# Moving a patch load behind the turn of z and the spreading of the squared lengths in the DMA queue of a ViT layer

## The diff under test

In the steady turn `load(G, 0)` is issued behind `turn_z(F)` and `spread_x2(F)`, directly ahead of `turn_probs(A, 12)`; before, it was issued directly ahead of `turn_z(F)`. In the opening, `line_x2(second)` is issued behind two loads of the third image where it was ahead of them; those two loads still stand ahead of `turn_z(second)`. All else is as it was.

```diff
                 if Z is not None:
                     turn_sw(Z, 1)
+                if F is not None:
+                    turn_z(F)
+                    spread_x2(F)
                 if G is not None:
                     load(G, 0)
-                if F is not None:
-                    turn_z(F)
-                    spread_x2(F)
                 if A is not None:
                     turn_probs(A, 12)
                     turn_probs(A, 13)
...
                 load(second, 2)
                 load(second, 3)
-                line_x2(second)
                 load(third, 0)
                 load(third, 1)
+                line_x2(second)
                 turn_z(second)
                 spread_x2(second)
```

More of the change, by code:

```diff
@@ L524, in body @@
                     turn_sw(Z, 1)
-                if G is not None:
-                    load(G, 0)
                 if F is not None:
@@ L529, in body @@
                     spread_x2(F)
+                if G is not None:
+                    load(G, 0)
                 if A is not None:
```

## The program it belongs to

```python
h = einsum('bnk,ek->bne', patches, W) + b            # 441 tokens of 768 values -> 256
z = layernorm(h)                                     # per image 441 x 256
x2 = sum(z * z); d2 = x2[:, None] + x2[None, :] - 2 * z @ z.T   # own token excluded
adj = the 32 nearest tokens of each token by d2
q, k, v = split(z @ Wqkv)                            # 8 heads of 64
h = h + softmax(where(adj, q @ k.T / 8, -inf)) @ v @ Wout + bout
h = h + slice_attention(layernorm(h))                # 8 heads, 64 slices
```

## Where the time went without the edit

| what | value |
|---|---|
| median of 3 runs | 2906.76 us (2904.38 to 2907.74) |
| the profiled execution's own time | 2923.7 us |
| its span | 2921.6 us |
| mean granted TensorE clock | 0.95 |
| busy PE / DVE / ACT / POOL | 89% / 80% / 66% / 74% |
| queue q1, share of 16 DMA engines | 75.2% |

### Its profile

One profiled execution on the slowest core, in us unless ns is written; L12 is line 12 of the kernel. 1 busy time (PEld: TensorE's weight loads), 2 busy tenths in 40 slices (PEclk: granted clock), 3 DMA queues, 4 the chain that ended last, 5 costly groups with the idle time before them and its releaser, 6 DMA issues. The chain is left out here.

```text
span 2921.6 us, 63814 instructions
## 1 busy us (share of the span) xinstructions
PE 2603.6 (89%) x19042; PEld 1569.6 (54%) x19042; DVE 2348.8 (80%) x6801; ACT 1930.9 (66%) x4293; POOL 2156.6 (74%) x2596
## 2 busy tenths in 40 slices
PE   5789889999899999889999999999989999999875
PEld 3345555555555555555555555555555555555443
DVE  5778878888888988888888888888878898888742
ACT  1566666767676766666676766676767677677752
POOL 1677787878778877778777777787777877777751
PEclk8899999999999999999999999999999999999987
DMA  4677787887877788777778777878877878878651
GB/s 127 114 138 126 125 140 130 140 143 135 130 135 139 128 146 137 126 126 145 131 136 144 128 131 138 139 124 148 141 122 133 143 129 141 144 128 131 108 97 33
DMA packets 1368856, 379.87 MB, mean 130 GB/s; under 512 B 1274144, under 2 KB 1367104, under 8 KB 1368512
## 3 DMA queue, kind: packets, MB, share of 16 engines
q1 hardware_dynamic: 1368512, 375.79, 75.2%
HBM read 63.30 MB, written 14.52 MB: 27 GB/s over the span
## 5 line engine op out<-in xcount | busy, mean ns | idle before, releaser
L2276 POOL TENSOR_TENSOR probs<-en,probs 128x441 f16<-128x441 f32 x896 | 912.3, 1039 | 281.8 <-ACT probs L1218 280.1
L1218 ACT ACTIVATE probs<-sm,rec 128x441 f16<-128x441 f32 x896 | 559.8, 660 | 386.7 <-issue 241.4
L2270 POOL TENSOR_SCALAR en<-sm,rec 128x441 f32<-128x441 f32 x896 | 601.2, 684 | 238.3 <-DVE rec L1687 237.9
L1207 ACT ACTIVATE sm<-sm,nmx 128x441 f32<-128x441 f32 x896 | 582.8, 654 | 27.0 <-DVE nmx L1680 26.6
L1680 DVE CUSTOM_DVE_ANT_0 sm<-scores,mask 128x441 f32<-128x441 f32 x896 | 518.0, 612 | 35.7 <-POOL en L2270 14.1
L742 PE MATMUL front<-wtok_s,patches 128*128 128x256 f32 x1536 | 367.1, 389 | 28.1 <-DMA patches<-xt 15.0
L742 PEld LDWEIGHTS front<-wtok_s,patches 128*128 128x128 f32 x1536 | 287.8, 192 | 95.8 <-issue 50.4
L1770 DVE MATCH_REPLACE8 score<-top,score 128x441 f32<-128x441 f32 x512 | 304.7, 603 | 0.0
L1768 DVE MAX8 top<-score 128x8 f32<-128x441 f32 x512 | 289.8, 608 | 3.4
L667 PE MATMUL front<-zT 128*128 128x441 f16 x256 | 113.3, 443 | 154.6 <-DMA zT<-res 151.1
L732 PE MATMUL rest<-probsT,v_h 128*64 128x441 f16 x2048 | 239.9, 355 | 11.3 <-DVE fx_l L1598 9.9
(11 more groups left out here) (235 smaller groups left out, 7237.6 us busy)
## 6 DMA issues: line engine op xcount, KB each, us to landing
patches<-xt SPq DMA_DIRECT2D x96, 384.0 KB, 4.5
probsT<-probs SPq DMA_TRANSPOSE x1024, 3.3
patches<-xt SPq DMA_DIRECT2D x64, 192.0 KB, 3.6
out<-res SPq DMA_DIRECT2D x32, 384.0 KB
x<-x2line SPq DMA_DIRECT2D x32, 220.5 KB, 4.1
x2line<-x2row SPq DMA_DIRECT2D x128, 0.5 KB
swT<-sw_hl SPq DMA_TRANSPOSE x128
out<-res SPq DMA_DIRECT2D x32, 57.0 KB
```

The lines of the kernel that those rows point to most:

```text
L1207: A_(sm[n][:, 0:TOKENS], sm[n][:, 0:TOKENS], ACT.Exp, scale=-1.0, bias=nmx[:, n:n + 1], accum_out=den[:, n:n + 1]).then_inc(exp_done, 1)
L1218: A_(probs[n][:, 0, 0:TOKENS], sm[n][:, 0:TOKENS], ACT.Copy, scale=rec[:, n:n + 1]).then_inc(high_done, 1)
L2270: G_.tensor_scalar(en[j][:, 0:TOKENS], sm[n][:, 0:TOKENS], rec[:, n:n + 1], 1.0, ALU.mult, ALU.mult)\
L2276: G_.tensor_tensor(probs[n][:, 1, 0:TOKENS], en[j][:, 0:TOKENS], probs[n][:, 0, 0:TOKENS], ALU.subtract)\
```

## On the chip

Faster: a run takes 1.1% less time than it did.

The changed kernel takes 2874.56 us (median of five runs, 2866.55 to 2889.9); beside it the kernel before took 2906.76 us. The ratio is 0.9889, with a 95% interval of 0.9867 to 0.9911: 1.1% faster, 32 us, where 112 us were forecast; 2874.56 us lies 4.6 us above the forecast range of 2730 to 2870 us. The profiled execution took 2889.9 us, with a span of 2887.8 us and a mean granted clock of 0.959.

What follows compares the result with a forecast made beforehand. The prediction took the turn boundary as the bound, where TensorE waits for z and ScalarE for step 12's transposes, both held by z's issue. It took 4 us in 28 turns, 112 us, giving 2795 us, range 2730 to 2870.

Steps and rivals of the forecast that it cites:

- the load ahead of z cost z's transpose 6 us of issue: At the turn boundary's queue: z transpose's issue takes 8.20 us behind the load, 1.94 without; load or its crowding costs 6.3 us.
- some 6 were forecast: At the turn boundary: landing of z moves by some 6 us, more than TensorE's wait for it.
- the spread would wait for the line of squared lengths: In the queue behind z's transpose: spread not free at once, issued 4.78 us after that transpose's start, held by the line.
- step 12 would start 3 us earlier: Transposes of A's softmax step 12: issue from about 1453.6 instead of 1456.60, 3 us earlier.
- ScalarE would have its buffers 3 us earlier: ScalarE's softmax at the turn boundary: gets its buffers about 3 us earlier; the later scores need them.
- The 4 us per turn that the forecast added up: Sum over the turn boundary: 4 us taken in 28 turns, 112 us, so 2795 us.
- TensorE could keep the whole 4.9 us per turn: TensorE's wait for the turned z, 151.1 us over 31 turns: TensorE could gain the whole 4.9 us per turn.
- The other side that was named: Crowding moves with the load: step 12's transposes stall 6.3 us, 1 to 2 us lost in 29 turns, about 2950 us; slower 0.10.

## Review

### Why the prediction was right in direction and wrong in size

The main cause of the outcome: the next wait in the same place hardly moved. ScalarE's write of step 0 of image B's softmax needs a buffer that the transposes of A's softmax step 12 empty (`turn_probs(A, 12)`). They landed only 0.84 us earlier in each turn (13.30 to 12.46 us after GpSimd ends the last data that the z transpose reads; all times of a turn below count from there), and the turn became 1.12 us shorter (86.29 to 85.18 us); over 28 turns that is 31 of the 33.8 us by which the profiled span shrank. That z itself (the normalized tokens that `turn_z` transposes for TensorE) came 4.7 us earlier bought nothing beyond it that the runs show, with ScalarE's program in this order.

- **That the load ahead of z cost z's transpose 6 us of issue** was right for that place in the queue: 8.00 us became 2.02 in the median, and 7.84 became 3.02 in the mean. z lands at 7.0 us instead of 11.7, 4.7 us earlier where some 6 were forecast, and TensorE's wait for it, at the product that begins a turn, went from 151.1 to 32.3 us over the span.
- **That the spread would wait for the line of squared lengths** (`spread_x2` broadcasts what `line_x2` writes) was right: it is issued at 4.99 us, against the forecast 4.8 us after the start of z's transpose.
- **That step 12 would start 3 us earlier** was right of its issue: 8.91 became 6.06, 2.85 us.
- **That ScalarE would have its buffers 3 us earlier** is the step that failed. It took the issue for the landing. From first issue to first landing took 4.4 us before and 6.4 us after the change, with the spread and the load, both just issued, ahead in the same queue. With the load put behind these transposes, and nothing else changed, that way took 5.65 us, they landed at 10.80 us, the turn was 83.02 us and the kernel took 2820.49 us, 0.9668 of the kernel before and close to the 0.9615 that was forecast. So the load made 0.75 of the 2.0 us, and 0.91 us of later issue besides; what made the rest was not isolated. The 4 us per turn that the forecast added up from this came out at 1.12.
- **That TensorE could keep the whole 4.9 us per turn** failed by the same. It won 118.8 us where it waits for z and gave 78.0 back a little later, where it waits for ScalarE's copy of the turned tokens (2.2 us before, 80.2 us after). This copy stands in ScalarE's program behind the write that needs step 12's buffers. With the copy put ahead of that write the wait was gone and the kernel took 2845.42 us, 0.9765 of the kernel before, but the score products then waited 59.3 us for VectorE (12.6 us with the change alone). So program order is a good part of the loss, not all of it.
- **The other side that was named**, that the crowding moves on to step 12, is what happened in part: 2 us of slower landing, not 6.3. It ate most of the gain without turning it. With a further transfer of 384 KB between the load and step 12 it did turn: the landing went to 13.78 us in the mean, where it was 13.39 before the change, and the kernel took 2937.59 us, 1.0111 of the kernel before, with z still issued early.

What a later landing costs can be read from pairs of kernels: with the load moved behind steps 12 and 13, 1.66 us of earlier landing gave 2.16 us of turn, and with the load moved from there to ahead of the line of squared lengths another 0.83 us gave 1.54. Part of the surplus over 1 to 1 goes with the clock: the time at the lower granted clock over the span is 291 us before, 237 after the change and 148 with the load behind steps 12 and 13. How much of the turn it explains was not isolated.

What first slowed z: behind the line's 4-byte writes and one transpose the load's packets took 8.7 us to go by, and 2.1 us with the load ahead of that line. It is the line, and no transpose is needed: in the opening of the kernel before two such loads stood directly behind the line's writes and landed in 12.0 and 12.7 us, with 9.47 us of issue for z behind them; with the two loads ahead of the line they landed in 3.7 us each and z's issue took 1.96. Loads directly behind transposes land in 4.3 us. The Trainium skill says in "DMA: Bandwidth & Descriptors", under "Specifications", that a transfer below 512 bytes makes the DMA engine read, modify and write. That fits the direction; no run here shows the mechanism.

### What to carry to other kernels

When two engines wait side by side at one boundary, list the transfers that each waits for and put a time on the landing of both: the move in the shared queue freed one here by 4.7 us and the other's landing by 0.84, and it was worth about what the other moved. Price a transfer by the time until it lands behind what is queued ahead, not by when its issue starts. A load with slack (here some 40 us until its use) belongs where it goes by fast and holds up nothing urgent; in this kernel that was ahead of the slow write of the line of squared lengths (2779.32 us, 0.953 of the kernel before) and neither behind that write nor between two waits.

### What the runs showed of the hardware

One queue's order decided far more than its bytes: 384 KB moved by a few places in it was worth from 0.9889 to 0.953 of the time, with the same 379.87 MB per launch in the kernel before and the changed one. The Trainium skill states in "DMA: Bandwidth & Descriptors", under "Two DMAs through the same engine are not ordered", that within one queue of one DMA engine descriptors start in order and are pipelined. The trace doesn't tell a packet's engine; over all engines it fits as to the start, for in the kernel before z's first packets started 6.5 us after z's issue, and 1.3 us before the last of the load's ended.

The line's write, 4 transfers of 0.5 KB, held the spread in the changed kernel until 4.99 us after the end of z's low part, some 9 us after the last of the four was issued; a load of 384 KB behind transposes alone lands in 4.3 us, and behind this write in 10.6 us.

TensorE's clock follows the waits. In the kernel before it fell from 2.4 to 1.2 GHz in TensorE's wait for z. After the change it fell 0.7 us after the end of the wait for the tokens, at 1439.46 us, in the product that follows, L871, which took 1.41 us instead of 1.02. The windows are of before (the first) and after (the second and third), the granted clock being the third number from the end:

```profile
1457.00:1460.00 3.00, 0.42 (x2) 0.23 (x3) 0.00 (x0) 0.00 (x0) 0.00 (x0) 0.50 1.06 177
```

```profile
1437.30:1440.30 3.00, 1.55 (x6) 0.48 (x10) 2.53 (x8) 1.95 (x6) 2.86 (x3) 0.86 1.05 208
1440.30:1443.30 3.00, 3.00 (x23) 1.20 (x16) 0.94 (x3) 2.89 (x7) 3.00 (x4) 0.57 1.00 189
```
